# Adding a block's sum to its tile in two interleaved halves

### What is the reference?

```python
h = jnp.maximum(_layernorm(x, axis=-1), 0.0)
x = x + _L0_gnn_ref(h, L0_gnn_weight, L0_gnn_bias, src, dst, edge_weight)

def _L0_gnn_ref(x, weight, bias, rows, cols, vals):   # rows = src, cols = dst
    support = jnp.matmul(x, weight)
    msgs = vals[:, None] * support[cols]
    out = jax.ops.segment_sum(msgs, rows, num_segments=x.shape[0])
    return out + bias
```

### Which lines change?

Each add of 256 columns becomes two of 128. A half waits for all adds but the one directly ahead of it, which goes to other columns. The counts that others wait for are doubled.

```diff
                         row = t["x"][:, bass.ds(tile[k], 1), :].rearrange("p a f -> p (a f)")
-                        freed(dve, s["added"], 4 * q + k)
-                        nc.vector.tensor_tensor(row, row, p_red[k // 2][:, k % 2 * F:(k % 2 + 1) * F], ALU.add).then_inc(s["added"], 1)
+                        for half in range(2):
+                            lo, hi = half * F // 2, (half + 1) * F // 2
+
+                            freed(dve, s["added"], 2 * (4 * q + k) + (half - 1))
+                            nc.vector.tensor_tensor(row[:, lo:hi], row[:, lo:hi], p_red[k // 2][:, k % 2 * F + lo:k % 2 * F + hi], ALU.add).then_inc(s["added"], 1)
...
-                dve.wait_ge(s["added"], 4 * NQ)
+                dve.wait_ge(s["added"], 8 * NQ)
...
                         if k % 2 == 0:
-                            freed(pe, s["added"], 4 * q + k - 2)
+                            freed(pe, s["added"], 2 * (4 * q + k - 2))
```

### What did one profiled run look like?

How to read it: one execution, slowest core, us unless ns; L and a number is a source line. 1 busy time by engine, 2 the same in 40 slices (tenths; PEclk the granted TensorE clock), 3 DMA queues, 4 the chain that set the end, 5 groups by cost and what they waited for, 6 DMA issues and landing times. The chain is left out here.

```text
span 5723.2 us, 77123 instructions
## 1 busy us (share of the span) xinstructions
PE 4340.5 (76%) x14421; PEld 2704.4 (47%) x14421; DVE 3967.4 (69%) x13233; ACT 2521.1 (44%) x7575; POOL 3345.5 (58%) x3571
## 2 busy tenths in 40 slices
PE   5677888878899997888888656666666467777774
PEld 3355666665444443333333334444444345555553
DVE  5566666666322225666666678888888789999998
ACT  3366666777222220000000245555554477766663
POOL 3677776760000005777777667777776477777772
PEclk9799999999999997656665677877788777777776
DMA  7899787876444443333333234444443355555553
GB/s 242 325 325 279 220 261 230 259 244 195 128 147 147 147 147 117 106 105 106 105 106 105 81 87 113 113 112 113 112 113 91 111 161 161 162 159 158 161 161 111
DMA packets 537854, 904.76 MB, mean 158 GB/s; under 512 B 74646, under 2 KB 397047, under 8 KB 532290
## 3 DMA queue, kind: packets, MB, share of 16 engines
q0 software_dynamic: 162608, 464.27, 27.4%
q1 hardware_dynamic: 374802, 435.88, 24.9%
HBM read 594.94 MB, written 308.81 MB: 158 GB/s over the span
## 5 line engine op out<-in xcount | busy, mean ns | idle before, releaser
L1637 POOL DMA_INDIRECT a_rows<-head_table,a_index x1664 | 1583.6, 952 | 537.2 <-issue 370.3
L1263 POOL DMA_INDIRECT e_rows<-msg_table,e_index x832 | 786.8, 946 | 1165.8 <-DVE e_index L1274 930.6
L1961 PE MATMUL a_psum<-a_rows,a_S 128*128 128x272 f32 (+1 forms) x3328 | 1214.1, 525 | 70.0 <-DVE agg L1856 68.9
L1324 PE MATMUL e_psum<-e_rows,e_S 128*128 128x256 f32 x1664 | 870.0, 640 | 184.9 <-DMA e_rows<-msg_table,e_index 121.6
L1227 POOL DMA_INDIRECT sorted<-e_sent,e_index x832 | 806.5, 969 | 333.4 <-issue 192.1
L1961 PEld LDWEIGHTS a_psum<-a_rows,a_S 128*128 128x128 f32 x3328 | 821.0, 263 | 287.4 <-DVE agg L1856 117.7
L1856 DVE TENSOR_TENSOR agg<-agg,a_psum 128x128 f32 (+2 forms) x3328 | 812.1, 284 | 79.5 <-PE a_psum L1961 61.7
L1324 PEld LDWEIGHTS e_psum<-e_rows,e_S 128*128 128x128 f32 x1664 | 388.3, 285 | 666.7 <-DMA e_rows<-msg_table,e_index 279.1
L1052 DVE TENSOR_TENSOR x<-x,e_pred 128x256 f32 x1072 | 451.1, 421 | 344.2 <-PE e_pred L1172 192.4
L742 PE MATMUL n_pm<-agg,n_hT 128*128 128x512 f32 x1568 | 686.6, 596 | 0.0
L1172 PE MATMUL e_pred<-e_back,e_S 128*128 128x256 f32 x2144 | 566.8, 403 | 63.5 <-DVE x L1052 36.7
(11 more groups left out here) (309 smaller groups left out, 5885.7 us busy)
## 6 DMA issues: line engine op xcount, KB each, us to landing
e_back<-sorted SPq DMA_DIRECT2D x268, 520.0 KB, 5.3
msg_table<-n_msg SPq DMA_DIRECT2D x49, 2048.0 KB, 7.5
a_loc_row<-loc_step SPq DMA_DIRECT2D x104, 512.0 KB
e_loc_row<-loc_half SPq DMA_DIRECT2D x104, 256.0 KB
a_rows<-head_table,a_index POOLq DMA_INDIRECT x1664
sorted<-e_back SPq DMA_DIRECT2D x24, 1040.0 KB
sorted<-zero SPq DMA_DIRECT2D x24, 1040.0 KB
sorted<-s_zeros POOLq DMA_DIRECT2D x16, 1040.0 KB
```

What stands on the lines that cost most here:

```text
L1263: nc.gpsimd.indirect_dma_start(rows[:, u, g, :], None, t["msg_table"][:, :], bass.IndirectOffsetOnAxis(ap=index[:, u, g:g + 1], axis=0)).t ...
L1324: last = nc.tensor.matmul(p_sum[g // 2][:, g % 2, :], S[:, u % 2, g, :], rows[:, u, g, :], start=True, stop=True)
L1637: nc.gpsimd.indirect_dma_start(rows[:, u, g, 0:F + H], None, t["head_table"][:, :], bass.IndirectOffsetOnAxis(ap=index[:, u, g:g + 1], axi ...
L1961: nc.tensor.matmul(p_sum[g % 4][:, 0:WL], S[:, u, g, :], rows[:, u, g, 0:WL], start=True, stop=True).then_inc(s["sum_done"], 1)
```

### What were the times without the change?

| | before |
|---|---|
| median of 3 runs, us | 5738.57 |
| profiled execution, us | 5724.9 |
| its span, us | 5723.2 |
| TensorE busy | 4340.5 us (76%) |
| VectorE busy | 3967.4 us (69%), 13233 instructions |
| ScalarE busy | 2521.1 us (44%) |
| GpSimd busy | 3345.5 us (58%) |

### Faster or slower?

Run time went down by 0.52%.

The changed kernel takes 5712.78 us (median of five, 5708.82 to 5716.94). Five runs of the kernel before beside it have a median of 5740.69 us. The ratio is 0.9948, interval 0.9932 to 0.9964: about 28 us faster, 0.5%.

The account below looks back on a forecast made before the run. The prediction took GpSimd's scatter issue to bound the first 1000 us and the two-bank exchange between TensorE and VectorE the tail. Gains of 0 to 8 us and 4 to 7 us led to 5730 us, range 5717 to 5741.

Parts of the forecast that it names:

- GpSimd sets the pace of the first 1000 us, so expect 0 to 8 us there: First 1000 us: GpSimd issues 832 scatters while VectorE has slack; gain 0 to 8 us through TensorE freed earlier.
- In the tail the adds fall from 0.98 to 0.92 us a pair, and nothing else in the turn moves: 4 to 7 us: After the last scatter: two-bank loop falls to 2.42 us, 1.35 and 0.15 us unchanged; 4 to 7 us over 60 turns.
- The halves overlap as they do in the relation stage: Tail adds: as in that stage, four interleaved halves take 0.92 us, each following the last by 0.23 us, waits hidden.
- The strongest way to be slower: Tail: halves don't overlap, four cost 1.12 us, not 0.98; 8 us more over 60 loops, about 5747 us; slower: chance 0.09.

### Why was the prediction wrong?

The forecast was 5730 us, a few microseconds faster than the 5738.57 us of before; the measured time is 5712.78 us, 28 us faster than the runs beside it. The direction was right, the size was not.

**The main cause.** Whole adds to a tile wait for each other, and the wait makes a pair last 0.98 us; the four adds of one quad (four blocks that are read back together) held VectorE from 853.08 to 855.26 us. Interleaved halves overlap, and the same four blocks are done in 1.84 us. That is 0.34 us a quad. In the first 1000 us, in which GpSimd scatters the messages of five groups of batches (a batch is 8 steps of 128 edges), it pays out of proportion in one group, the fourth, which fell from 295.5 to 277.5 us. VectorE's instructions run in the order of the program, and there the counts for the next group stand behind the adds: the adds at 853.08 and 854.28, the counts at 855.58. TensorE uses the counts (856.20) before it forms the next messages (856.95). In five of the group's 26 batches TensorE waited 2.83 or 2.84 us for them, and its granted clock was 0.50 (1.2 GHz) behind each wait. In four of the five the messages were only 2.56 to 2.78 us ahead of GpSimd, which then stood idle twice, for 1.4 to 2.9 us, so that the batch took 13.1 to 14.4 us. With the halves TensorE waited 2.28 to 2.56 us in these four, the messages were 3.4 to 6.6 us ahead, and the batches took 10.1 to 10.3 us: 14.3 us of the group's 18.0. When whole adds and their waits were kept and only the counts were moved ahead of the adds, the group fell to 275.3 us as well and the kernel to 0.9960 of its time (0.9946 to 0.9973). The fifth group, with as many quads and no counts, took 249.4 us before and 250.7 after. Halves up to the last scatter alone gave 0.9959 (0.9946 to 0.9973), halves in the tail behind it alone 0.9976 (0.9966 to 0.9986).

**"GpSimd sets the pace of the first 1000 us, so expect 0 to 8 us there": this step failed.** The fourth group alone gained 18.0 us, and with halves in these first 1000 us alone, whole adds in the tail, the kernel took 5706.85 us beside 5730.97. I read 333.4 us of idle time ahead of the scatters, mostly "issue", as GpSimd's own pace. A gap of 0.30 us stands before nearly every scatter, 832 x 0.30 = 250 us, and that is GpSimd's pace; the rest is 25.6 us before the first scatter, and stalls. Those of the four batches named ScalarE's message, which waited for TensorE, which waited for VectorE. A mean over 832 scatters hid these eight gaps of 1.4 to 2.9 us. When the halves were made to wait for each other, the scatters stretched from 1113.3 to 1384.4 us: adds that are slow enough set the pace of the scatters, too.

**"In the tail the adds fall from 0.98 to 0.92 us a pair, and nothing else in the turn moves: 4 to 7 us": right in kind, a term too small.** A pair did become 0.92 us. A turn of the tail (TensorE's start on one quad to its start on the next) fell from 2.48 to 2.31 us, 0.17 and not 0.06, because the stretch from TensorE's start to VectorE's start, which I took as fixed at 1.35 us, became 1.25 (1389.84 to 1391.09), and the two pairs of a quad run as one. Why that stretch is 0.10 us shorter isn't settled by a run. Some turns wait for the load of the rows instead, so the tail as a whole, from the last scatter to the last add, gained 8.1 us (172.3 to 164.2), and not 60 x 0.17 = 10.

**"The halves overlap as they do in the relation stage" (a later stage that already adds so): right.** Four took 0.92 us in both. The strongest way to be slower, that they would not overlap, shows in the kernel whose halves each wait for the one ahead: four take 1.58 us and the kernel 6062.36 us, 1.0583 of its time (1.0563 to 1.0604). I had priced that at 8 us, with four halves at 1.12 us and the tail alone in view. With whole adds whose wait was removed by sending every second block's sum elsewhere the kernel took 5693.32 us, ratio 0.9936 (0.9922 to 0.9949): the wait is the cost; halving hides it and keeps every sum.

What stays open: how the 3 to 4 us that such a batch loses divide between the longer wait, the slower clock and the lead that the messages had lost before it. In the rows of one batch the wait differs by 0.28 us, and the messages and the reduce behind it by 0.94 and 0.76 us. The slower clock alone doesn't cost a batch that time: in the changed kernel it was 0.50 behind a wait of 2.53 us too, the reduce took 3.34 us, and the batch, with its messages 6.6 us ahead, took 10.1 us.

### What carries over to other kernels?

An instruction that waits for its own engine's last result can cost more than itself (here whole adds start 0.56 us apart with the wait and 0.33 without it): split it so that the wait goes to the result before the last, and keep the pieces independent, or the split costs more than it saves. Look in an in-order queue at what stands behind the instruction that gets shorter, and at who waits for that; price it in the batches that stall and not in the mean, and look there at how far the work is ahead of the engine that needs it: the same wait cost nothing with a lead of 6.5 us and 3 to 4 us with one of 2.6. Before shortening work that others queue behind, try to move what is urgent ahead of it: here that alone was worth as much as the halves in the body.

### What did the runs show of the hardware?

Two adds of 0.42 us take 0.98 us from start to end if the second waits for the first, and 0.75 us if it does not (starts 0.33 us apart); halves of 0.28 us start 0.21 us apart when they alternate (four in 0.92 us) and 0.43 us apart when each waits for the last (four in 1.58 us). The Trainium skill, "VectorE: DVE Perf Modes", section "The DRAIN you can't avoid", says, from a measurement of eight copies, that a semaphore after each operation costs nothing extra and that operations can't be chained faster without it. These adds differ: a half starts 0.43 - 0.21 = 0.22 us later where it waits for the one ahead, so here the measurement decides.

TensorE's granted clock was 0.50 (from 857 to 860 us) behind an idle time of 2.84 us, and 1.00 (from 855 to 861 us) behind one of 2.56 us in the same batch of the changed kernel. In four other batches of the kernel before, TensorE idled 2.83 or 2.84 us at this place; the clock fell to 0.50 each time, and the messages behind it took 1.57 to 2.07 us in place of 1.13. Behind shorter idle times the rows show either level: in another batch of the changed kernel it was 0.50 (from 823.5 to 826.8 us) behind 2.53 us, and in the kernel with halves up to the last scatter alone 0.50 (from 847 to 850 us) behind 2.29 us. So the length of the idle time alone doesn't tell the level here. The Trainium skill, "TensorE: Matmul & The Clock Gate", section "HAM oscillation — how this bites in real kernels", describes waits for DMA between bursts of matmuls, after which each burst begins at the lower clock. Here the waits are for VectorE; the rows agree behind those of 2.83 and 2.84 us, and in part only behind the shorter ones.
